# A GpSimd wait on a later block's gate ahead of every second pair of result scatters

### What does this kernel compute?

```python
logits = xt @ Wg.T + bg
top_vals, top_idx = jax.lax.top_k(logits, TOPK)          # 2 of 16 experts
rw = jax.nn.softmax(top_vals, axis=-1)
gu = jnp.einsum('th,ehf->tef', xt, Wgu) + bgu[None]
gate = jnp.minimum(gu[..., ::2], LIMIT)
up = jnp.clip(gu[..., 1::2], -LIMIT, LIMIT)
gated = (up + 1.0) * gate * jax.nn.sigmoid(gate * ALPHA)
out_e = jnp.einsum('tef,efh->teh', gated, Wd) + bd[None]
out = jnp.einsum('teh,te->th', out_e, cw)                # cw: rw at the chosen experts
```

### Which lines change?

In the experts' stage, the step q in which GpSimd scatters block q-5 now begins, where q is even and at least 10, with a wait until VectorE has written the gate of block q (or of the last block). Nothing else is changed. In step 10 that is block 5's scatter waiting for block 10's gate. Steps 10, 12, ... 44 have the wait.

```diff
             def send(q, u, i):
                 if block_live(q, 5):
+                    if q % 2 == 0 and q >= 10:
+                        pool.wait_ge(s["gate_ok"], min(q + 1, BPAIRS))
                     for t in range(tiles(q - 5)):
                         wait(pool, "z_ok", q * 2 - 9 + t if tiles(q - 5) == 2 else q * 2 - 8)
                         to = rows_in[:, (q - 5) % NBUF, t, P + 1:ROW].bitcast(U32)
```

### Where does the old version spend its time?

One profiled execution on the slowest core, in us unless ns is written; L12 is line 12 of the kernel. 1 busy time (PEld: TensorE's weight loads), 2 busy tenths in 40 slices (PEclk: granted clock), 3 DMA queues, 4 the chain that ended last, 5 costly groups with the idle time before them and its releaser, 6 DMA issues.

```text
span 631.0 us, 20049 instructions
## 1 busy us (share of the span) xinstructions
PE 541.9 (86%) x6760; PEld 456.3 (72%) x6760; DVE 519.6 (82%) x1482; ACT 484.8 (77%) x1366; POOL 450.0 (71%) x555
## 2 busy tenths in 40 slices
PE   2899999999999999999999999988678777777800
PEld 1578898988999989898899899977435455655500
DVE  5879999999999999999999999989675555655616
ACT  1899999999999999999999999987624545545500
POOL 9996585988989879898898898770551555556640
PEclk9999999999999999999999999998789987898965
DMA  9872383174163847328317515760012322222139
GB/s 260 227 274 54 56 293 69 39 251 134 31 163 97 282 121 273 78 49 304 91 21 231 168 40 138 251 132 6 23 44 75 82 74 73 70 74 65 38 106 319
DMA packets 69701, 81.63 MB, mean 129 GB/s; under 512 B 8116, under 2 KB 47564, under 8 KB 69604
## 3 DMA queue, kind: packets, MB, share of 16 engines
q1 hardware_dynamic: 56244, 67.60, 36.9%
q0 software_dynamic: 4352, 8.47, 4.0%
q10 hardware_dynamic: 9008, 4.30, 2.5%
HBM read 18.82 MB, written 46.31 MB: 103 GB/s over the span
## 4 chain that ended last, share of the span: by engine, by line
PE 66%; DVE 9%; issue 7%; ACT 6%; DMA 3%; another core or an unknown queue 2%; ACTq 2%; POOL 2%; SPq 2%; POOLq 0%; DVEq 0%
PE bank L1260 16%; PE bank L1258 16%; PE bank L1259 15%; PE bank L1378 8%; PE bank L1430 5%; PE bank L1466 2%; DMA ctx_sb<-results 2%; ACT probs L564 1%; PE bank L1524 1%; ACTq L462 1%; PE bank L1497 1%; POOL results L833 1%; DVE pT L1071 1%; SPq L444 1%
## 5 line engine op out<-in xcount | busy, mean ns | idle before, releaser
L564 ACT ACTIVATE probs<-bank,nbias 128x128 f32<-128x128 f32 x512 | 146.4, 369 | 4.2
L833 POOL DMA_INDIRECT results<-z,stage x72 | 71.0, 986 | 67.8 <-ACT z L618 47.3
L1071 DVE TENSOR_TENSOR pT<-bank,pT 128x512 f16<-128x512 f32 x128 | 87.6, 685 | 11.4 <-ACT pT L576 8.4
L1050 DVE TENSOR_REDUCE qmax<-bank 128x4 f32<-128x512 f32 x128 | 87.1, 680 | 2.3 <-remote 1.4
L1259 PE MATMUL bank<-keys,q_pad 128*128 128x128 f16 x480 | 86.8, 219 | 0.3 <-issue 0.3
L1258 PE MATMUL bank<-keys,q_pad 128*128 128x128 f16 x480 | 86.8, 219 | 0.0
L1260 PE MATMUL bank<-keys,q_pad 128*128 128x128 f16 x480 | 86.8, 219 | 0.0
L576 ACT ACTIVATE pT<-bank 128x512 f16<-128x512 f32 x128 | 78.2, 611 | 8.3 <-PE bank L1378 5.8
L1378 PE MATMUL bank<-ident,probs 128*128 128x128 f32 x512 | 78.5, 276 | 5.7 <-DVE pT L1071 3.2
L770 POOL DMA_INDIRECT places<-payload,slots x64 | 65.3, 1020 | 16.3 <-issue 12.2
L1258 PE MATMUL bank<-xT,w_qkv 128*128 128x256 f16 x256 | 70.0, 273 | 1.1 <-DVE xT L879 0.8
(11 more groups left out here) (261 smaller groups left out, 2011.4 us busy)
## 6 DMA issues: line engine op xcount, KB each, us to landing
places<-z SPq DMA_DIRECT2D x8, 4160.0 KB
q_pad<-q_nat SPq DMA_DIRECT2D x120, 128.0 KB, 2.4
stage<-places SPq DMA_DIRECT2D x64, 65.0 KB
ctx_sb<-results SPq DMA_DIRECT2D x14, 256.0 KB, 4.9
ctx_sb<-in_ctx_dram ACTq DMA_DIRECT2D x4, 512.0 KB, 10.5
stage<-in_L_ffn_Wgu_dram SPq DMA_DIRECT2D x1, 2048.0 KB, 9.4
out_dram<-x_sb ACTq DMA_DIRECT2D x7, 256.0 KB, 5.5
stage<-in_L_xattn_W_qkv_dram SPq DMA_DIRECT2D x3, 512.0 KB, 6.3
```

Of the source, the lines that this page charges most:

```text
L564: last = nc.scalar.activation(probs[:, b, k, :], score_bank[b][:, k * P:(k + 1) * P], ACT.Exp, bias=nbias[:, b, k:k + 1], scale=exp_scale)
L833: nc.gpsimd.indirect_dma_start(out=results, out_offset=bass.IndirectOffsetOnAxis(ap=to, axis=0), in_=z[:, (q - 5) % NZ, t, :], in_offset=None,
L1050: nc.vector.tensor_reduce(qmax[:, r % 2, :], score_bank[r % 2][:, :].rearrange("p (h k) -> p h k", h=4), AX.X, ALU.max).then_inc(s["qmax_o ...
L1071: nc.vector.tensor_tensor(pT[:, r % 2, LO, :], pt_bank[:, :], pT[:, r % 2, HI, :], ALU.subtract).then_inc(s["pt_lo"], 1)
```

### What were the times without the change?

| | |
|---|---|
| measured time | 635.53 us, median of 3 runs (631.36 to 636.72) |
| the profiled execution's own time | 632.76 us |
| its span | 631.0 us |
| busy shares | TensorE 86%, VectorE 82%, ScalarE 77%, GpSimd 71% |
| GpSimd's 72 result scatters | 71.0 us busy, 67.8 us idle before them, 47.3 of it until ScalarE's z |
| experts' stage, 484 to 605 us | granted clock of TensorE 0.83 to 1.00 in 20 us stretches |

### What did the forecast say?

TensorE and its partners were taken to set the pace, unchanged by the wait, with only the end delayed: 635.5 + 1.4, about 637 us. It predicted 636.8 us, range 631 to 641.

### Did it help?

Slower: a run takes 1.2% more time than it did.

The changed kernel takes 642.49 us, median of 10 runs (638.96 to 644.80); the kernel before takes 635.98 us beside it (10 runs). The ratio is 1.0116, with a 95% interval of 1.0082 to 1.0150: slower by 1.2%, 6.5 us. The profiled execution took 639.72 us, with a span of 637.8 us against 631.0.

The account below looks back on a forecast made before the run.

Parts of the forecast that it names:

- TensorE and its partners set the pace of the blocks: Experts' stage: they take about 2.9 us a block, GpSimd keeps up, and the wait leaves TensorE's pace unchanged.
- the pauses: Unexplained pauses of the experts' stage: if they fell elsewhere, the end might move by less; no row promises it.
- 0.7 us of margin for a pair of blocks: GpSimd in the experts' stage: four scatters take 5.1 us of the 5.8 us for two blocks, leaving 0.7 us.
- The delay is well within the z and row buffers: Scatters start about 4 us later; z buffers are reused after about 17 us, row buffers freed twelve blocks on.
- The way to 643 us: Slower case: margin fails, delays pile up, buffers free too late, TensorE waits; about 643 us, chance 0.18 (over 1% slower).
- The end moves by 1.4 us: Last blocks: block 35's scatters start at about 598.7 instead of 597.26, then nine run back to back; about +1.4 us.

### Why was the prediction wrong?

The prediction said 636.8 us, within 1% of before, with a range of 631 to 641, and the kernel takes 642.5, against 636.0 before (ratio 1.0116, 1.0082 to 1.0150). The main cause: the wait gathers the scatters of two blocks into one batch, GpSimd works them off in fewer and longer unbroken runs (17 that begin before the last gate instead of 20, a run being scatters with at most 0.33 us between them), and the engines that wait for TensorE's results pause longer beside them. VectorE's idle time ahead of the gates grows from 47.6 to 52.7 us, and the stage from its first gate to its last from 119.4 to 124.4 us. It is not the clock: TensorE is busy 93.7 us of that stretch instead of 93.2, at a granted clock of 0.92 instead of 0.93, and idle 30.7 us instead of 26.2. With the gate taken out and the same pairs made by a wait for both blocks' z, the kernel was still slower by 0.8% (0.4 to 1.1). With the gate's wait in every step, so that twice as many steps are held back but none is gathered with another on purpose, it was as fast as before (ratio 1.0001, 0.9971 to 1.0030), with 23 runs up to the last gate.

Point by point:

- *TensorE and its partners set the pace of the blocks, GpSimd keeps up, so its delay costs nothing before the end and TensorE's pace stays unchanged.* This step failed, and it is what put the +4.9 us at nothing. The pace (2.9 us a block in the prediction's rows, 3.1 over the whole stage) was not TensorE's own: with the first scatter of every two-tile block left out in the kernel before, in one run, the same 40 gates took 95.1 us instead of 119.4 (2.4 us a block), and the idle time ahead of them fell from 47.6 to 22.6 us; about 19 of the 24.3 us were TensorE's idle time, the other 5 its shorter busy time at a clock of 1.00 instead of 0.93. In the profile before, the first four gates of the stage, ahead of any scatter, start at 477.52, 479.34, 481.11 and 483.02, 1.8 us apart, though these steps hold hardly any down products yet. GpSimd was thus no passenger with 0.7 us to spare, but what the pace hung on. The prediction saw the pauses, called them unexplained and left them out of the sum.
- *0.7 us of margin for a pair of blocks.* As a sum of busy times (5.1 of 5.8 us) it was true, but it does not keep batches apart. In the changed kernel the batch of two late blocks ran into the next one, seven scatters without a break from 579.62 to 588.31, beside a pause of 6.8 us ahead of a gate; behind the first gate, the longest pause before was 5.1 us.
- *The delay is well within the z and row buffers.* Right: from 484 us on, no wait of ScalarE's z or of TensorE's transposes ends on a late DMA in the trace after. SyncE did wait longer before it asked for rows, 18.2 us in 12 waits for landed scatters instead of 14.2 in 7, but the rows still came early enough. The rows of the last block were asked for at 583.36, and their gate was at 600.80. The way to 643 us that the prediction named, buffers that come free too late and make TensorE wait, gives nearly the right time by a mechanism that was not at work; that it comes close is luck.
- *The end moves by 1.4 us, as GpSimd works off a backlog of scatters.* The mechanism was right and the size too small: from the last gate to the last scatter it was 13.6 us instead of 10.6, +3.0, as eleven scatters started behind the last gate and not nine. In these traces it is the lesser part, and with the waits of the last steps left out, the kernel was still slower by 1.0% (0.6 to 1.4).
- Nor is the loss at one place, as far as the times tell: with the waits of steps 32 and 34 alone it was 0.24% (0 to 0.5), with those of steps 10 to 30 alone 0.6% (0.2 to 1.0).

What stays open is how a run of scatters holds the others up. The trace shows TensorE's matmuls recorded and the engine that needs them starting up to some microseconds later, 0.9 us after the last scatter of the batch at the first pause (489.86 to 490.80 us, before the change) and 1.6 us at the longest one of the changed kernel (588.31 to 589.95). Whether GpSimd's own work on a scatter does it, or the transfers that follow, was not parted: leaving scatters out takes both away. Nor is the number of runs the whole measure: with the waits of steps 32 and 34 alone there were 18 up to the last gate and a loss of 0.24%, with those of steps 10 to 30 alone 19 and 0.6%. And the length of one pause doesn't tell the loss of time: with the waits of steps 32 and 34 alone a pause of 8.9 us stood beside seven scatters, but the time grew by 0.24%.

### What carries over to other kernels?

Judge a wait that gathers work into batches by what stands still beside a batch, and not by whether the engine's busy time still fits. Where several engines pause together and go on together shortly after another one ends a run, that engine may set the pace however much idle time it shows; leave some of its work out once and see whether the pace moves. And don't read a place of loss from two single traces: try the place alone, and the rest alone.

### What did the runs show of the hardware?

- The pace of the stage depends on GpSimd's indirect DMAs: 72 of 0.98 us gave 119.4 us for 40 gates, and 40 of them gave 95.1 us, in one run. TensorE's clock was then granted at 1.00 (the 2.4 GHz level) in every window from 484 to 580 us, where the kernel before had 0.83 to 1.00 in 20 us windows.
- Beside an unbroken run of scatters, VectorE and ScalarE start on TensorE's results microseconds after the matmuls are recorded (before 488 and at 490.80 us at the first pause before the change). In the changed kernel, every pause of more than 2 us ahead of a gate behind the first stands beside such a run of at least three scatters; the longest was 5.1 us before the change and 6.8 us, beside seven scatters, after it.
- A scatter is recorded as 0.98 us, but the last one landed 2.06 us after its start before the change and 2.09 us after it. By the Trainium skill, "Perfetto Trace Analysis", section "DMA Instruction — SWDGE (GPSIMD)", the recorded end is that of the making of descriptors and not that of the transfer; the trace agrees.
- Scatters that begin about 0.1 us after VectorE has begun to multiply the gate by its sigmoid take longer: 1.13 us at 600.14 in the changed kernel (VectorE's product at 600.00) and 1.19 us at 518.43 with the wait in every step (product at 518.35), against 0.98 us as a rule; the mean rose from 986 to 1002 ns, 1.1 us for all 72. By the Trainium skill, "GPSIMD Engine Reference", section "Key points", GpSimd shares its interfaces to SBUF with VectorE, with contention where a VectorE instruction has two inputs in SBUF. The trace agrees for these scatters: gate and sigmoid are two inputs in SBUF. VectorE's gates, which read TensorE's bank, were not longer (455 ns in both). It doesn't explain the pauses, in which VectorE runs nothing.
